# End of a mixture-of-experts kernel rearranged, slots found with the maximum operation, rank marks moved into the tile loop

**Profiler page.** How to read it: one execution, slowest core, us unless ns; L and a number is a source line. 1 busy time by engine, 2 the same in 40 slices (tenths; PEclk the granted TensorE clock), 3 DMA queues, 4 the chain that set the end, 5 groups by cost and what they waited for, 6 DMA issues and landing times.

```text
span 210.1 us, 4195 instructions
## 1 busy us (share of the span) xinstructions
PE 196.0 (93%) x1067; PEld 162.0 (77%) x1067; DVE 145.1 (69%) x434; ACT 84.4 (40%) x223; POOL 90.9 (43%) x103
## 2 busy tenths in 40 slices
PE   8869899998899989999999999999999999966993
PEld 5448677786877979999999999899999999933441
DVE  0699999989978588888755655955555555486433
ACT  2265675414005566666634334343433443350000
POOL 0253312000057758777577777753344433360000
PEclk9999999999889999999999999999999999995555
DMA  6980125666315899889424444444222321995412
GB/s 219 375 313 2 53 77 141 137 137 142 69 51 171 268 280 299 288 244 329 150 96 134 130 145 128 136 138 133 97 75 82 107 70 32 344 268 178 156 50 100
DMA packets 21448, 33.32 MB, mean 159 GB/s; under 512 B 3280, under 2 KB 16472, under 8 KB 21339
## 3 DMA queue, kind: packets, MB, share of 16 engines
q1 hardware_dynamic: 17347, 23.73, 36.8%
q0 software_dynamic: 3792, 8.40, 12.8%
q10 hardware_dynamic: 288, 0.93, 1.2%
HBM read 20.72 MB, written 8.26 MB: 138 GB/s over the span
## 4 chain that ended last, share of the span: by engine, by line
PE 78%; DVE 9%; DMA 8%; issue 2%; ACT 1%; SPq 0%; DVEq 0%
PE bank L1170 20%; PE bank L1191 17%; PE bank L1045 8%; PE bank L1155 5%; PE bank L1180 4%; PE bank L1298 4%; PE bank L1069 4%; PE bank L1162 3%; PE bank L1291 3%; DMA blocks<-xr 3%; DMA results<-spare,goal_i 3%; DMA split<-results 3%; PE bank L1118 2%; PE bank L1034 2%; DVE stats L571 2%
## 5 line engine op out<-in xcount | busy, mean ns | idle before, releaser
L387 POOL DMA_INDIRECT results<-spare,goal_i x47 | 48.3, 1027 | 39.0 <-DVE spare L848 32.6
L1191 PE MATMUL bank<-arena,spare 88*128 x188 | 48.2, 379 | 0.0
L380 POOL DMA_INDIRECT blocks<-rows,fetch_i x32 | 32.0, 1000 | 35.1 <-DVE fetch_i L753 25.7
L1170 PE MATMUL bank<-split,xg_hi 128*128 x188 | 45.4, 324 | 1.1 <-issue 0.8
L1170 PEld LDWEIGHTS bank<-split,xg_hi 128*128 128x128 f32 x188 | 32.7, 188 | 1.8 <-issue 1.8
L1191 PEld LDWEIGHTS bank<-arena,spare 88*128 88x128 f32 x188 | 31.9, 189 | 2.7 <-issue 0.2
L828 DVE TENSOR_TENSOR spare<-bank,spare 128x176 f32<-128x176 f32 x47 | 16.0, 341 | 21.9 <-ACT spare L531 21.1
L1170 PE MATMUL bank<-split,xg_lo 128*128 x94 | 30.3, 322 | 0.0
L531 ACT ACTIVATE spare<-bank 128x176 f32<-128x176 f32 x47 | 14.9, 317 | 36.6 <-PE bank L1170 35.8
L848 DVE COPY spare<-bank 128x256 f32<-128x256 f32 x47 | 19.8, 422 | 12.5 <-PE bank L1191 12.4
L526 ACT CAST xg_hi<-bank 128x256 fp32r<-128x256 f32 x47 | 17.5, 372 | 27.1 <-PE bank L1155 26.5
(11 more groups left out here) (169 smaller groups left out, 269.0 us busy)
## 6 DMA issues: line engine op xcount, KB each, us to landing
xg<-blocks SPq DMA_DIRECT2D x46, 128.0 KB, 2.3
spare<-w_in SPq DMA_DIRECT2D x16, 352.0 KB, 5.2
arena<-w_in SPq DMA_DIRECT2D x1, 2816.0 KB
split<-results SPq DMA_DIRECT2D x2, 1024.0 KB, 7.0
spare<-wpack SPq DMA_DIRECT2D x3, 385.0 KB, 7.6
blocks<-xr SPq DMA_DIRECT2D x4, 256.0 KB, 6.3
rows<-blocks SPq DMA_DIRECT2D x4, 256.0 KB, 2.3
spare<-results SPq DMA_DIRECT2D x1, 1024.0 KB, 5.8
```

Of the source, the lines that this page charges most:

```text
L380: pool.indirect_dma_start(out=blocks[:, t % BRING, :], out_offset=None, in_=rows[:, :], in_offset=bass.IndirectOffsetOnAxis(ap=fetch_i[:, ...
L387: pool.indirect_dma_start(out=results[:, :], out_offset=bass.IndirectOffsetOnAxis(ap=goal_i[:, j:j + 1], axis=0), in_=result[:, slot, :], ...
L1170: ins = pe.matmul(dst, a[:, par, half, :], split[:, bass.ds(e, 1), w, cols].rearrange("p a n -> p (a n)"), start=False, stop=half == KD - ...
L1191: ins = pe.matmul(dst, e_ht[:, par, half, :], w2[:, bass.ds(e, 1), half, :].rearrange("p a n -> p (a n)"), start=half == 0, stop=half == 1)
```

**Timings so far.**

| | us |
|---|---|
| median of 3 runs (213.86 to 214.66) | 214.22 |
| profiled execution's own time | 212.09 |
| span of that execution | 210.1 |
| PE busy | 196.0 (93%) |
| DVE busy | 145.1 (69%) |
| ACT busy | 84.4 (40%) |
| POOL busy | 90.9 (43%) |

**Computes.**

```python
def _xattn(teacher_logits, teacher_features, Wq, bq, Wk, bk):   # 4 x 256 x 256, 4 x 256 x 128
    query = jnp.einsum('bnc,dc->bnd', teacher_features, Wq) + bq
    key = jnp.einsum('bnc,dc->bnd', teacher_features, Wk) + bk
    energy = jnp.einsum('bnd,bmd->bnm', query, key)
    attention = jax.nn.softmax(energy, axis=-1)
    return jnp.einsum('bln,bmn->blm', teacher_logits, attention)

def _moe_forward(hidden_states, ...):       # T=1024 tokens, D=256, 16 experts, top 4, INTER=176
    x = hidden_states.reshape(-1, D)
    logits = x @ gate_w.T
    scores = jax.nn.softmax(logits.astype(jnp.float32), axis=-1)
    _, indices = lax.top_k(scores, TOP_K)
    weights = jnp.take_along_axis(scores, indices, axis=1) * ROUTE_SCALE
    dense_w = jnp.zeros((T, N_EXPERTS), x.dtype).at[jnp.arange(T)[:, None], indices].add(weights)
    def body(acc, params):
        w1e, b1e, w2e, b2e, w3e, b3e, gw = params
        h = jax.nn.silu(x @ w1e.T + b1e) * (x @ w3e.T + b3e)
        out = h @ w2e.T + b2e
        return (acc + gw[:, None] * out, None)
    y, _ = lax.scan(body, jnp.zeros_like(x), (w1, b1, w2, b2, w3, b3, dense_w.T))
    z = jax.nn.silu(x @ sw1.T + sb1) * (x @ sw3.T + sb3) @ sw2.T + sb2
    return (y + z).reshape(B, S, D)

x = x + _xattn(_layernorm(x), ctx_1024, ...)
x = x + _moe_forward(_layernorm(x), ...)
```

**Change tried.**

- Slots: a chosen expert's slot is now found as the maximum of (chosen times a constant, minus slot), eight maxima of 16 values, instead of a product and a reduction over 512. A token's choices come in the order of their slots, as ranks do.
- The marks of ranks (`rank`) are made at tile 17 of the loop instead of in routing.
- PE's sixth hidden-layer product moves ahead of the search, and DVE makes the table of goals and the low part of x before it adds the first base sums.
- GpSimd's split of the bias table moves behind its small standard-deviation work.
- End: the eight bias products go into four banks ahead of the wait for rank 2, ten filler products follow, then eight weighting products. The first rank's addition moves into the last three tiles, and ScalarE's diagonals into the last two. The copy of the dense weights is cut in two.

`set_spread`, `low_x` and `low_weights` only change their place in the file.

```diff
 GROUP = 8
 BRING = 20
 GATHERS, EARLY, LATER = 8, 12, 8
-EARLY_RANKS, COUNTED = TOPK - 1, 22
+ABOVE = 2 * TT * TOPK * P
+EARLY_RANKS, COUNTED, FILL = TOPK - 1, 22, 10
 WARM = 17
 
 EW, WRING, LATE = KD * 2 * INTER, 3, 9
@@ -142,6 +143,7 @@
         total = sb("total", [P, E])
         start = sb("start", [P, E])
         slot_of = sb("slot_of", [P, TT, E])
+        lowest = sb("lowest", [P, TT, 8])
         slot_i = sb("slot_i", [P, CH], I32)
         slot_ri = sb("slot_ri", [P, CH], I32)
         slot_ti = sb("slot_ti", [P, CH], I32)
@@ -154,8 +156,6 @@
         marks = flat_rows[:, 0:CH * BLOCKS].bitcast(BF16).rearrange("p (g a t c) -> p g a t c", g=CH // GROUP, a=2, t=BLOCKS)
         in_block = flat_rows[:, CH * BLOCKS:CH * BLOCKS * 3 // 2].bitcast(BF16).rearrange(
             "p (g t c) -> p g t c", g=CH // GROUP, t=BLOCKS)
-        slot_hit = flat_rows[:, CH * BLOCKS * 3 // 2:CH * BLOCKS * 3 // 2 + CH * E].rearrange(
-            "p (t k e) -> p t k e", t=TT, k=TOPK)
         pair_i = sb("pair_i", [P, BLOCKS], I32)
         tile_i = sb("tile_i", [P, BLOCKS], I32)
         fetch_i = sb("fetch_i", [P, BLOCKS], I32)
@@ -358,18 +358,20 @@
             pool.tensor_tensor(gate_lo[:], cb[:, GW:TAB].rearrange("p (k e) -> p k e", k=KD), gate_hi[:].bitcast(F32),
                                ALU.subtract).then_inc(small_lo, 1)
             pool.wait_ge(small_lo, 1)
+            first_std(2)
+            first_std(3)
+            second_std(0)
+            second_std(1)
+            pool.wait_ge(xn2_ready, 2)
+            pool.wait_ge(q_done, TH)
+            pool.wait_ge(k_done, TH)
+            pool.memset(weigh_t, 1.0).then_inc(ones_set, 1)
+            second_std(2)
+            second_std(3)
+            pool.wait_ge(xn2_ready, B)
             pool.tensor_tensor(btab[LO:2 * LO, :], cb[LO:2 * LO, TAB:TAB + 2 * INTER], btab[LO:2 * LO, :].bitcast(F32),
                                ALU.subtract).then_inc(small_lo, 1)
             pool.wait_ge(small_lo, 2)
-            first_std(2)
-            first_std(3)
-            second_std(0)
-            pool.wait_ge(q_done, TH)
-            pool.wait_ge(k_done, TH)
-            pool.memset(weigh_t, 1.0).then_inc(ones_set, 1)
-            second_std(1)
-            second_std(2)
-            second_std(3)
 
             last_result = pool.to_reg(CH * P - 1)
 
...
@@ -530,6 +532,12 @@
                 at_least(act, t_h, j - 1)
                 act.activation(e_silu[:, par, :], bank[:, UP + par, 0:INTER], ACT.Silu).then_inc(t_silu, 1)
 
+            def diagonals(first):
+                act.wait_ge(t_xt, TILES)
+                act.wait_ge(weight_ready, 1)
+                for t in range(first, first + TT // 2):
+                    act.activation(diag[:, t, :], cb[:, IDENT:IDENT + P], ACT.Copy, scale=weight[:, t, 2:3]).then_inc(diag_ready, 1)
+
             def copy_h(j, par):
                 act.wait_ge(t_ht, j + 1)
                 at_least(act, t_down, j - 1)
@@ -543,6 +551,8 @@
                 if j + 3 < E:
                     high_weights(j + 3)
                 copy_h(j, par)
+                if j >= TILES - 2:
+                    diagonals((j - TILES + 2) * TT // 2)
 
             copy_x(0, 0)
             gate_step(5, 1)
@@ -551,10 +561,8 @@
             high_weights(2)
             each_tile(tile)
             act.wait_ge(dense_done, 1)
-            act.copy(dense_t[:, :], bank[0:E, 0:2, :].rearrange("e n q -> e (n q)")).then_inc(dense_copied, 1)
-            act.wait_ge(weight_ready, 1)
-            for t in range(TT):
-                act.activation(diag[:, t, :], cb[:, IDENT:IDENT + P], ACT.Copy, scale=weight[:, t, 2:3]).then_inc(diag_ready, 1)
+            for n in range(2):
+                act.copy(dense_t[:, n * HALF:(n + 1) * HALF], bank[0:E, n, :]).then_inc(dense_copied, 1)
 
         @block.vector
         def _(dve):
@@ -708,15 +716,20 @@
                 dve.wait_ge(counts_done, 1)
                 link(dve.tensor_copy(total[:], bank[:, CNT, P:P + E]))
                 running(start[:], total[:])
-                link(dve.tensor_tensor(slot_of[:], bank[:, CNT, 0:P].rearrange("p (t e) -> p t e", t=TT),
-                                       start[:].unsqueeze(1).broadcast_to((P, TT, E)), ALU.add))
+                dve.wait_ge(chosen_ready, B)
+                link(dve.scalar_tensor_tensor(slot_of[:], chosen[:], float(ABOVE), start[:].unsqueeze(1).broadcast_to((P, TT, E)),
+                                              ALU.mult, ALU.subtract))
+                link(dve.tensor_tensor(slot_of[:], slot_of[:], bank[:, CNT, 0:P].rearrange("p (t e) -> p t e", t=TT),
+                                       ALU.subtract))
 
             def locate():
 
+                for t in range(TT):
+                    ins = dve.max(lowest[:, t, :], slot_of[:, t, :])
+                link(ins)
+                link(dve.tensor_scalar(slot_i[:].rearrange("p (t k) -> p t k", t=TT), lowest[:, :, 0:TOPK], -1.0, float(ABOVE),
+                                       ALU.mult, ALU.add))
                 dve.wait_ge(rows_out, 16 * B)
-                link(dve.tensor_tensor(slot_hit, hit[:], slot_of[:].unsqueeze(2).broadcast_to((P, TT, TOPK, E)), ALU.mult))
-                with nc.allow_low_precision(reason="whole numbers below 2 ** 12, one of them not zero: exact"):
-                    link(dve.reduce_sum(slot_i[:], slot_hit.rearrange("p t k e -> p (t k) e"), AX.X))
                 dve.tensor_scalar(slot_ti[:], slot_i[:], P.bit_length() - 1, None, ALU.arith_shift_right)
                 link(dve.tensor_scalar(slot_ri[:], slot_i[:], P - 1, None, ALU.bitwise_and))
                 dve.tensor_copy(slot_t[:], slot_ti[:])
...
@@ -860,6 +857,8 @@
                     low_weights(j + 3)
                 if j == 0:
                     add_base(3)
+                if j == COUNTED - 5:
+                    rank()
                 if j == COUNTED - 3:
                     count_ranks()
                 if j == COUNTED + 2:
@@ -869,11 +868,39 @@
                     weights_by_rank()
                 if j > 0:
                     copy_result(j - 1, (slot - 1) % RING, 1 - par)
+                if j >= TILES - 3:
+                    add_rank(0, range(TT)[3 * (j - TILES + 3):3 * (j - TILES + 4)])
+
+            def add_rank(r, tiles):
+
+                dve.wait_ge(weight_ready, 1)
+                dve.wait_ge(early_in[r], 16)
+                if r > 0:
+                    dve.wait_ge(first_added, TT)
+                for t in tiles:
+                    dve.scalar_tensor_tensor(x1[:, t, :], picked[r][:, t, :], weight[:, t, r:r + 1], x1[:, t, :],
+                                             ALU.mult, ALU.add).then_inc((first_added, second_added)[r], 1)
 
             def add_base(n):
 
                 dve.tensor_tensor(x1[:, 2 * n:2 * n + 2, :], bank[:, n, :].rearrange("p (t d) -> p t d", t=2),
                                   x1[:, 2 * n:2 * n + 2, :], ALU.add).then_inc(base_ready, 1)
+
+            def set_spread(j, slot):
+
+                at_least(dve, t_down, j + (1 - RING))
+                dve.tensor_copy(spread[:, slot, :], onehot[:, j:j + 1].broadcast_to((GROWS, P))).then_inc(spread_set, 1)
...
@@ -925,7 +952,6 @@
             mark_chosen(3)
             shift_logits()
             step(2, 0)
-            rank()
             place()
             locate()
             mark_rows(0)
@@ -942,32 +968,25 @@
             set_spread(1, 1)
             step(4, 0)
             low_weights(1)
+            goal_table()
+            low_x(0, 0)
             dve.wait_ge(down_done, SC)
             add_base(0)
+            step(5, 1)
+            low_x(1, 1)
             add_base(1)
-            goal_table()
-            step(5, 1)
-            low_x(0, 0)
-            low_x(1, 1)
             product(0, 0)
             low_weights(2)
             each_tile(tile)
             copy_result(TILES - 1, (TILES - 1) % RING, (TILES - 1) % 2)
 
-            dve.wait_ge(weight_ready, 1)
-            for r in range(2):
-                dve.wait_ge(early_in[r], 16)
-                if r > 0:
-                    dve.wait_ge(first_added, TT)
-                for t in range(TT):
-                    dve.scalar_tensor_tensor(x1[:, t, :], picked[r][:, t, :], weight[:, t, r:r + 1], x1[:, t, :],
-                                             ALU.mult, ALU.add).then_inc((first_added, second_added)[r], 1)
+            add_rank(1, range(TT))
 
             def add_sums(t):
 
                 dve.wait_ge(weighted, t + 1)
                 dve.wait_ge(second_added, t + 1)
-                dve.tensor_tensor(x1[:, t, :], bank[:, 2 + t % SUMS, 0:D], x1[:, t, :],
+                dve.tensor_tensor(x1[:, t, :], bank[:, 2 + t // 2, t % 2 * D:(t % 2 + 1) * D], x1[:, t, :],
                                   ALU.add).then_inc(sums_ready, 1)
 
             def finish(t):
@@ -1254,12 +1273,12 @@
             enter_h1(4)
             leave(2)
             enter_h3(3)
+            enter_h1(5)
             find(0)
```

(38 more changed lines are left out.)

**Forecast.** The prediction took the kernel to be bound by TensorE after the 47 tiles. From 214.2 us it took 8 off for the end and 1.5 for routing, added 0.7 for the stall, giving 205.4 us, range 202.5 to 209.3.

**Effect.** New time over old: 0.9686, so faster.

The changed kernel took 208.03 us in the median (206.64 to 210.97, 4 runs) against 214.32 us for the kernel before beside it. The ratio is 0.9686 with a 95% interval of 0.9624 to 0.9748: 3.1% faster. One of the four runs of the changed kernel, the one of 210.97 us, was disturbed: it is in this median and left out of the ratio, and the other three have a median of 207.45 us. The forecast was 205.4 us with a range of 202.5 to 209.3. The profiled execution took 206.64 us with a span of 204.4 us, against 212.09 and 210.1 before. The spans differ by 5.7 us, and it is this 5.7 us that the traces can place.

A forecast was written before the change was run, and what follows sets the result against it.

The forecast's parts named there:

- The gain at the end: Weighted-sum stage: biases and filler done during the wait for the third rank's read, so the end comes about 8 us earlier.
- A stall in the last tiles: Last three tiles: DVE blocks on the first rank's read, last products start up to 1.5 us late; charged 0.7 us.
- Biases and filler would last to about 192 us: Weighted-sum stage: eight biases at 0.57 us each and ten filler products fill the wait until about 192.
- The clock would then stay full: Weighted-sum stage, after biases and filler: the granted clock stays full because PE has hardly paused.
- Eight weightings would take 4.6 us: Weighted-sum stage: the eight weighting products after the filler take 4.6 us at full clock and end near 197.
- DVE's last additions and the stores would take 4.5 us: Kernel end: after products end near 197, DVE's additions and the last reads and stores set the end near 201.5.
- the case of half clock: Weighted-sum stage: if the clock stays at half, products end near 201.5 and about 5 us is saved.
- The gain in routing: Routing: lighter DVE work and the hidden-layer product moved ahead of the search save 1.5 us.
- the marks: Routing: DVE loses rank, slot product and reduction and gains eight maxima, giving marks about 2 us earlier.
- the search itself ends no sooner: Routing: PE's idle 1.38 us before the search is filled by the moved hidden-layer product, so the search gains no time.
- the product's time is saved behind it: Routing: moving the hidden-layer product ahead saves that product's time behind the search; counted as 1.5 us.
- Ranking inside the loop cost nothing: Tile loop: making the rank marks inside the loop instead of in routing costs little; no size given.

**Why the prediction held, and which of its terms did not.**

**The main cause, as the traces show it: TensorE needs 9.3 us instead of 15.9 us from the moment the third rank's data is there to its last product.** Before, TensorE did 14 bias and weighting products in turn after that read, 1.15 us each, from 190.7 to 206.6 us, all at a granted clock of 0.50 (1.2 GHz). After, the data is there at 189.7 us, 13.7 us after the issue of the first rank's read as before. By then most of the eight biases are done (187.4 to 191.9 us), ten filler products follow until about 194.2, and the eight weightings end at 199.04. Two things make the gain. Six biases no longer stand between the weightings, 6.9 us at the price before. And the eight weightings take 4.9 us instead of 9.2 at that price: laid directly behind each other, they start 0.85 us apart at half clock (0.427 us for each of the two instructions), and 0.43 us apart once the clock is full again. The kernel before shows the same at its end, where two weightings in a row took 2.02 us with the run-out of the last one, and a weighting behind a bias 1.15. Against both stands 4.4 us for which the weightings wait, with their data there, for the last biases and the filler. Why a change between the two kinds costs this at half clock, no run separates.

Counted from the issue of the first rank's read, TensorE's last product ends at 23.1 us instead of 29.6 (199.04 - 175.97 and 206.61 - 177.03), 6.5 us earlier, and 4.6 us of it reach the end of the span; the last DVE addition ends at 26.2 instead of 30.8. That is 4.6 of the 5.7 us by which the span is shorter, the largest part of the measured 3.1% gain. No run has this part of the change alone.

**The gain at the end was forecast at 8 us and measured at 4.6. This is the term that was mis-sized.** A stall in the last tiles, charged apart in the forecast and judged below, took 1.66 us of it; without it the end's gain would be about 6.3 us. From the issue of the first rank's read to the end of the span the forecast had about 24.5 us (a gain of 8.6, which it rounded to 8), and 28.4 were measured. The difference of 3.9 us comes from these steps:

- *Biases and filler would last to about 192 us, just past the arrival of the third rank's data.* On the forecast's own axis that is 15.0 us behind the first rank's read; they ended at 18.2. The biases began 1.3 us later than before, because of the stall. The biases themselves took 4.53 us against 4.6, by the luck told below. The filler had almost no time in the sum (0.3 us was left for it) and took 2.24 us. So 6.8 us of work stood in a wait of 2.3 us (187.4 to 189.7), and the weightings waited for this work, not for the read. All of it is on the path. Dropping the filler would save at most its 2.24 us, an estimate. The fourth rank's reads would hardly hold it back, as they land from 194.1 to 198.0 us. What the clock would do without the filler is open, and this was not tried.
- *The clock would then stay full, because TensorE hardly pauses.* It did not. The clock was 1.00 until 190.0, fell to 0.50 by 190.3 with thirteen of the sixteen bias instructions started, and was back at 1.00 from 197.0, after seven of the sixteen weighting instructions. TensorE had been without a break in products since 187.4, but had waited 1.44 us up to 183.5 for the stalled product, and 0.76 us ahead of the biases. The kernel before fell from 1.00 to 0.50 at about 189.3 us, in a wait of 2.49 us. Whether the filler helped the clock to return is open, and so is whether the stall made it fall; no run shows either.
- *Eight weightings would take 4.6 us.* They took 4.88, but that is luck, for the biases as for them: two errors cancel. The forecast took 0.57 us for a product at full clock, from four instructions in 1.13 us, which holds the run-out of the last one; laid in a row they start 0.43 us apart. The clock was half for the last biases and the first weightings, which made up for it.
- *DVE's last additions and the stores would take 4.5 us behind TensorE's last product.* They took 5.4. DVE needs 0.73 us for each of the eight row tiles, from the first pair of weightings (195.9 us) to 202.2, so it is DVE and no longer TensorE that sets the pace at the end, and 1.9 us of TensorE's 6.5 us do not arrive.

The forecast also gave about 5 us for the case of half clock. The 4.6 us are near it, but not by its reason, which was eight products at 1.15 us each, 9.2 us in all.

**The stall of DVE in the last tiles was named in advance and charged too little.** The first rank's addition now stands in the last three tiles, and the forecast charged 0.7 us for it. The read landed at 181.8 us (5.87 us after its issue, 0.3 later than taken), DVE waited 1.60 us for it and then made three additions before the tile's own product, TensorE waited 1.44 us, and the loop's end came 1.66 us later. Nothing of it was hidden behind the scatters: the last scatter is issued 1.5 us later against the same origin (10.95 us after the first read's issue instead of 9.44).

**The gain in routing, forecast at 1.5 us, came out near in size, by luck, and wrong in cause.** The loop starts 1.03 us earlier. But 0.99 us of this existed before routing. The traces put it to GpSimd's bias-table split and its memset, which the change moves away from two pairs of VectorE operations: the pairs took 1.33 and 1.16 us beside them and take 0.73 and 0.62 without. The forecast said nothing on this move. Routing itself made the marks 1.67 us earlier (about 2 was forecast) and gave 0.04 us at the first tile: the search waits for TensorE, busy with the hidden-layer product moved ahead of it, and then the row gather and the copy of tile 1 end last. That the search itself ends no sooner was right within 0.2 us; that the product's time is saved behind it was not.

On the two pairs, the Trainium skill's page "SBUF — State Buffer", section "SBUF: two separate sides", says that VectorE and GpSimd share a port pair that is an exclusive lock. It holds for a VectorE instruction in a 2-port performance mode, or one with two SBUF inputs against a GpSimd instruction that reads SBUF: the one that starts first has the pair for its whole length, and the other is blocked. The trace before agrees in time. In both pairs the stretched VectorE instruction started 0.14 and 0.19 us after GpSimd's and ended 0.15 us after it (1015 ns, started at 11.32 and ended at 12.34, against GpSimd's 11.18 to 12.18; its median is 402 ns). No run shows in which mode VectorE's instructions were.

**Ranking inside the loop cost nothing, as forecast.** Its three operations ran at 113.30 to 114.76 us, and over the 100 us of the loop that end at 177 before and 176 after TensorE was busy 99.72 us in both.

The sum with measured terms is about 1.0 us from the start of the loop (about all of it GpSimd's moved work), 6.3 from the end, minus 1.66 for the stall: 5.7 us, the difference of the spans. The 6.3 is no measurement of its own: it is the 4.6 with the stall added back. The forecast had 8.8.

**What to carry to other kernels.**

Before moving work of an engine into the last tiles of a loop, compare the time at which its data lands with the time at which that engine's next critical operation is due: here a read that landed 1.6 us late for an addition made the loop end 1.66 us later. Work laid into a wait must be shorter than what is left of the wait: here 6.8 us of biases and filler stood in 2.3 us. Give every part of such work a term of its own in the sum, at the lower of the two clocks that the trace shows nearby, and ask which engine sets the pace once the first one is faster. And look for single instructions far over their group's median beside another engine's: here two such, 1.0 and 0.9 us against 0.4, account for all of the loop's earlier start.

**What the runs showed of the hardware that was not expected.**

- The granted clock fell from 1.00 to 0.50 between 190.0 and 190.3 us while TensorE was issuing bias products without a pause since 187.4, and was back at 1.00 from 197.0 us, while it was issuing weightings without a pause.
- The kernel before had a dip to 0.50 (56 to 60 us) after TensorE had been busy only 0.02 of the 1.20 us up to 53.2 and then without a pause. In the kernel after, neither the pause of 1.60 us up to 59.1 nor the 0.58 of 2.00 us busy at 181.5 to 183.5 was followed by a fall before 190.0. So a pause of this length does not always bring one, and what decides it is open.
- At half clock a weighting product behind another took 0.85 us from start to start (two instructions, 0.427 us each), and 1.15 us where weightings and biases took turns.
- VectorE's SBUF-to-SBUF `TENSOR_SCALAR` (128x256) took 1015 and 901 ns beside a GpSimd operation of about 1 us, ending 0.15 us after it both times, and 335 to 416 ns else, while its addition out of PSUM beside the same memset took its usual 0.68 us.
